# A fused decoder layer: the gate's weight tile is allocated behind the identity instead of ahead of the expert stage's work tiles

### Which function is being tuned?

```python
for j in range(C):                      # C = 2
    gate = xt @ Wg[j] + bg[j]           # 8 logits, the best 6 kept, softmax
    h = einsum('th,nhe->nte', xt, Wup) + bup              # "up"
    h = silu(einsum('nte,nef->ntf', h, Wsw) + bsw) * h    # "switch"
    eo = einsum('nte,neh->nth', h, Wdn) + bdn             # "down"
    out = einsum('nth,tn->th', eo, w[:, :N])
    ...                                 # the same with two shared experts
    xt = res + out
```

### Which lines change?

The tile `w_gate` of 240 fp32r elements per partition (4 x 2 x 16 + 112), 960 bytes, is allocated behind `ident`. The eight tiles that stood behind it, from `rows` to `ident`, start 960 bytes lower in each partition; `row_space` and all that follows stay where they were. The three weight tiles ahead of it, 65,536, 28,672 and 65,536 bytes per partition, stay too. No instruction is added or removed.

```diff
         w_up = [sb(f"w_up_{s}", [P, UNITS, KT, E], F32R) for s in ("hi", "lo")]
         w_sw = [sb(f"w_sw_{s}", [P, 1 + N, ET, E], F32R) for s in ("hi", "lo")]
         w_dn = [sb(f"w_dn_{s}", [P, UNITS, ET, H], F32R) for s in ("hi", "lo")]
-        w_gate = sb("w_gate", [P, KT * C * 16 + 112], F32R)
         rows = sb("rows", [P, H], F32R)
         wt = sb("wt", [P, S], F32R)
         wb = sb("wb", [P, WB, S])
         h = sb("h", [P, ET, S])
         hp = [sb(f"h_{s}", [P, ET, S], F32R) for s in ("hi", "lo")]
         gp = [sb(f"g_{s}", [P, ET, S], F32R) for s in ("hi", "lo")]
         stage = sb("stage", [P, STAGES, PIECE])
         ident = sb("ident", [P, P], F32R)
+        w_gate = sb("w_gate", [P, KT * C * 16 + 112], F32R)
         row_space = sb("row_space", [64, S])
```

### What does the profiler show before the change?

How to read it: one execution, slowest core, us unless ns; L and a number is a source line. 1 busy time by engine, 2 the same in 40 slices (tenths; PEclk the granted TensorE clock), 3 DMA queues, 4 the chain that set the end, 5 groups by cost and what they waited for, 6 DMA issues and landing times.

```text
span 1477.0 us, 18738 instructions
## 1 busy us (share of the span) xinstructions
PE 1397.8 (95%) x6856; PEld 1127.8 (76%) x6856; DVE 868.4 (59%) x1938; ACT 537.9 (36%) x1185; POOL 182.1 (12%) x200
## 2 busy tenths in 40 slices
PE   7889989988998869999999999999999999999997
PEld 5667867876876657888888888888888888888885
DVE  5666576576667659755456545547454555544655
ACT  2783585287279235323122113213123212212321
POOL 2322131132122125500000000000000000000000
PEclk9999989999999979999999999999999999999999
DMA  7613740770382044300011100010200101100100
GB/s 262 188 36 108 228 108 30 219 195 23 113 249 58 1 130 129 101 29 29 15 58 58 43 0 11 33 57 1 89 12 1 37 9 56 65 37 1 34 10 28
DMA packets 50988, 106.75 MB, mean 72 GB/s; under 512 B 6049, under 2 KB 11937, under 8 KB 49233
## 3 DMA queue, kind: packets, MB, share of 16 engines
q1 hardware_dynamic: 50896, 105.56, 23.5%
HBM read 73.99 MB, written 31.56 MB: 71 GB/s over the span
## 4 chain that ended last, share of the span: by engine, by line
PE 62%; DVE 1%; ACT 0%; DMA 0%; issue 0%; SPq 0%; POOLq 0%; POOL 0%; DVEq 0%
PE acc L1343 24%; PE ring L1272 24%; PE ring L1332 12%; PE ring L1296 1%; PE ring L1319 1%; PE acc L1389 1%; PE acc L1362 0%; DMA stage<-in_Wsu 0%; PE ring L1414 0%; DVE stats L1543 0%; DVE stage L1539 0%; DVE h_lo L1484 0%; DVE g_lo L1503 0%; DVE h L1497 0%; SPq L1128 0%
## 5 line engine op out<-in xcount | busy, mean ns | idle before, releaser
L1245 ACT ACTIVATE ring<-ring,b_sw 128x512 f32<-128x512 f32 x128 | 84.7, 662 | 386.1 <-PE ring L1332 386.0
L1497 DVE TENSOR_TENSOR h<-h,ring 128x512 f32<-128x512 f32 x128 | 87.5, 684 | 215.8 <-ACT ring L1245 215.8
L1272 PE MATMUL ring<-x_parts_hi,w_up_hi 128*128 128x512 f32 x512 | 201.6, 394 | 1.5 <-DVE w_up_lo L1455 1.1
L1272 PE MATMUL ring<-x_parts_lo,w_up_hi 128*128 128x512 f32 x512 | 200.4, 391 | 0.0
L1272 PE MATMUL ring<-x_parts_hi,w_up_lo 128*128 128x512 f32 x512 | 199.6, 390 | 0.0
L1231 ACT ACTIVATE h<-ring,b_up 128x512 f32<-128x512 f32 x128 | 88.3, 690 | 216.2 <-PE ring L1272 199.2
L475 ACT ACTIVATE a_probs<-a_probs,a_ntop 128x512 f32<-128x512 f32 (+3 forms) x256 | 140.6, 552 | 29.1 <-DVE a_ntop L812 25.4
L808 DVE CUSTOM_DVE_ANT_0 a_probs<-a_s,a_dist 128x512 f32<-128x512 f32 (+3 forms) x256 | 110.2, 486 | 59.8 <-PE a_s L662 58.7
L1483 DVE CAST h_hi<-h 128x512 fp32r<-128x512 f32 x128 | 54.5, 426 | 128.2 <-ACT h L1231 128.2
L1272 PEld LDWEIGHTS ring<-x_parts_hi,w_up_hi 128*128 128x128 f32 x512 | 96.3, 188 | 23.5 <-DVE w_up_lo L1455 1.8
L1272 PEld LDWEIGHTS ring<-x_parts_hi,w_up_lo 128*128 128x128 f32 x512 | 96.4, 188 | 20.6
(11 more groups left out here) (213 smaller groups left out, 2711.7 us busy)
## 6 DMA issues: line engine op xcount, KB each, us to landing
qk_parts<-a_nat SPq DMA_DIRECT2D x32, 512.0 KB, 3.0
a_stack_q<-qk_parts SPq DMA_DIRECT2D x48, 256.0 KB, 5.1
a_stack_k<-qk_parts SPq DMA_DIRECT2D x48, 256.0 KB, 6.5
wb<-expert_weights SPq DMA_DIRECT2D x48, 256.0 KB, 3.4
a_probs_t<-in_xt SPq DMA_DIRECT2D x4, 1024.0 KB, 5.0
a_x<-in_x SPq DMA_DIRECT2D x4, 1024.0 KB, 8.4
x_rows<-a_x SPq DMA_DIRECT2D x16, 256.0 KB, 6.2
stage<-x_rows SPq DMA_DIRECT2D x16, 256.0 KB, 4.7
```

Of the source, the lines that this page charges most:

```text
L1245: act.activation(z[:], z[:], ACT.Silu, bias=b_sw[:, sw_of(u), m:m + 1]).then_inc(s_silu, 1)
L1272: mm = pe.matmul(bank(c, (f"h{m}", u))[:], w_up[a][:, u, k, m * P:(m + 1) * P], xt[b][:, k, :], start=(k == 0 and n == 0), stop=(k == KT - ...
L1497: dve.tensor_tensor(h[:, m, :], h[:, m, :], bank(c, (f"z{m}", u))[:], ALU.mult).then_inc(s_zread, 1)
```

### How long did it take before?

| what | value |
|---|---|
| median of three runs | 1479.13 us (1477.08 to 1479.23) |
| time of the profiled execution | 1478.71 us |
| its span | 1477.0 us |
| mean granted TensorE clock | 0.980 |
| TensorE matmul busy | 1397.8 us, 95% |
| VectorE busy | 868.4 us, 59% |
| ScalarE busy | 537.9 us, 36% |

### What was predicted before the run?

TensorE's matmul pitch in the gapless expert stage was taken as the bound. Gains of 8.9 us and perhaps 1.3 us, less some tenths hidden, made about 9 us off 1,479 us: 1,470 us, range 1,466 to 1,480 us.

### Faster or slower?

Faster: a run takes 0.86% less time than it did.

| what | before | after |
|---|---|---|
| median | 1478.32 us, 4 runs (1477.08 to 1479.23) | 1465.27 us, 4 runs (1464.26 to 1466.06) |
| ratio | | 0.9914, 95% interval 0.9898 to 0.993 |
| span of the profiled execution | 1477.0 us | 1463.6 us |
| TensorE matmul busy | 1397.8 us | 1383.7 us |
| mean granted TensorE clock | 0.980 | 0.979 |

The change takes 13.1 us off the median and 13.4 us off the span.

The account below looks back on a forecast made before the run.

Parts of the forecast that it names:

- The end is set by the pitch of the matmuls: Expert stage from 1000 us: TensorE has no gap, so other engines' or DMA gains and losses there do not count.
- What sets up and switch apart is where the streamed tile lies: Expert stage: same shapes and operand order, so a streamed tile 960 bytes off costs switch 5.8 ns a matmul.
- The rival: Switch and down groups: pitch hangs on something else, such as other engines; time stays 1,478 to 1,479 us, chance 0.25.
- the way to slower: Switch and down: tiles at equal offsets collide, 2,304 matmuls lose 3 ns each, 1,486 us; chance of slower 0.07.
- the size of the sum: Whole expert stage: 8.9 us from 1,536 matmuls, perhaps 1.3 us from 768 more; about 9 us off 1,479 us.
- a badly placed streamed tile: Switch and g-streaming down, 768 matmuls each: 960 bytes off costs 5.8 ns a matmul, 8.9 us together.
- a badly placed stationary one: Second-choice down, weights streamed against stationary g: 768 matmuls may gain 229.2 less 227.5 ns each, 1.3 us.
- the 227.5 ns of up: Up in the expert stage: streams x_parts, already at a multiple of 2,048 bytes, 24 matmuls in 5.46 us.
- The attention's 226.4 ns: Attention, where every tile was said to lie on a round address: 11 pitches take 2.49 us.
- a part hidden in the first pass: First pass of the expert stage, where weights are awaited: waiting hides some tenths of the gain.

### Why the time fell, and why the prediction fell short

**The cause.** TensorE reads two tiles at once in the expert stage: while it streams one through a matmul, it loads the stationary one of the next. The pitch, from the start of one matmul to the start of the next, depends on how far apart the two lie in the partition. When the streamed activations lay 960 bytes, modulo 2,048, from the weights, a 128x512 matmul had a pitch of 233.3 ns; at an offset of 0 it has 226.7. The change takes that offset away for switch and down. TensorE is busy without a gap from 571 us to its last matmul, so every nanosecond of pitch comes off the time: 1478.32 to 1465.27 us.

The overlap can be seen in the timeline of the kernel before. Its PEld row, 1049 to 1060 us:

```profile
1049.10 0.19 PEld L1343 LDWEIGHTS acc<-g_hi,w_dn_lo 128*128 128x128 f32 x1
1049.33 0.19 PEld L1343 LDWEIGHTS acc<-g_hi,w_dn_hi 128*128 128x128 f32 x1
```

Its PE row in the same stretch:

```profile
1049.09 0.39 PE L1343 MATMUL acc<-g_lo,w_dn_hi 128*128 128x512 f32 x1
1049.33 0.39 PE L1343 MATMUL acc<-g_hi,w_dn_lo 128*128 128x512 f32 x1
```

Each weight load starts with a matmul, lasts 0.19 us and ends before the next matmul; the load's own duration (187 to 188 ns) is the same at both pitches. The Trainium skill, page "TensorE: Matmul & The Clock Gate", section "Step-by-step: what each phase is for", gives TensorE two independent read ports and says: "Loading the next tile's weights doesn't steal SBUF read bandwidth from the running matmul." The measurement differs, for some placements: with the same loads, moving one of the two tiles changes the pitch by 6.7 ns, and moving both by 64 bytes changes nothing (1464.94 us). That it is the load that holds the stream up is argued from this and from the overlap; no run took the loads away.

**"The end is set by the pitch of the matmuls" was right.** From the down at 571.7 us to the last matmul on the chain the kernel lost 13.4 us and the span 13.4 us. Ahead of it, the stage's first up starts 1.2 us earlier in the changed kernel, and that is gone by 571.7 us; behind it nothing moved.

**"What sets up and switch apart is where the streamed tile lies" was right, as a distance and not as an address.** The prediction named both. With every tile of the kernel moved by 64 bytes the time stayed at 1464.94 us and each pitch at 226.7 ns, so a round address is not it. With h, wb and stage 64 bytes off but the tiles of up, switch and down at 0 and 1,024, the kernel took 1463.26 us, so the tiles of the other engines are not it. With only the high and low parts of h back at 960, switch alone returned to 233.3 ns and the kernel took 1470.98 us. And with the gate tile at its old place but 1,024 bytes long it took 1465.58 us: the move as such is not needed.

**The rival, that the pitch hangs on what other engines do meanwhile, was wrong:** VectorE is busy for 868 us in both kernels, and the time fell. So was the way to slower, that tiles at equal offsets collide: of all that ran, none was faster than equal offsets.

**The step that failed is the size of the sum.** It put a badly placed streamed tile at 5.8 ns a matmul, a badly placed stationary one at 1.7, up at nothing, and then took off 1.2 us. Four terms, each pitch from the chains of before and after, times all matmuls of the kind:

| matmuls | forecast | measured |
|---|---|---|
| switch, 768 | 5.8 ns each, 4.5 us | 6.67 ns, 5.1 us |
| down with g streamed, 768 | 5.8 ns each, 4.5 us | 6.67 ns, 5.1 us |
| down with g stationary, 768 | 1.7 ns each, 1.3 us | 2.5 ns, 1.9 us |
| up, 1,536 | none | 0.83 ns, 1.3 us |

The forecast took the 227.5 ns of up, 24 in 5.46 us, for the pitch of well-placed tiles. But up was itself slowed: its first six matmuls behind a slow switch start 230 ns apart and only the later ones 226.7, and the average hid it. The timeline of TensorE in the kernel before, with an up from 1017.94 to 1020.68 us and its seventh matmul at 1019.32:

```profile
1017.94 0.39 PE L1272 MATMUL ring<-x_parts_hi,w_up_hi 128*128 128x512 f32 x1
...
1019.32 0.39 PE L1272 MATMUL ring<-x_parts_hi,w_up_hi 128*128 128x512 f32 x1
...
1020.68 0.39 PE L1343 MATMUL acc<-g_hi,w_dn_hi 128*128 128x512 f32 x1
```

The attention's 226.4 ns, which the prediction also had, was nearer the floor of 226.7; with it in place of 227.5 the forecast's own terms would have given some 12.8 us. Then the 10.2 us that its terms do give were cut to 9 for a part hidden in the first pass. Some tenths were indeed hidden, but no more: 24 matmuls of switch and 24 of down run ahead of 571 us at the faster pitch, 0.3 us in all, and TensorE then waits longer by about as much.

The measured column adds up to 13.4 us, and that it meets the span's difference to the tenth is chance. By the starts of the matmuls from 571.5 us to the last, 13.5 us were gained: the four kinds gave 5.0, 4.9, 1.9 and 1.2 us, 13.0 in all; the other 0.5 us came from products that the forecast left out, those with the identity (0.2 us, for the identity's tile moved as well), with the bias rows (0.2) and with the gate's weights (0.1).

**What stays open.** Which part of the memory or of the read path makes the distance matter wasn't found. With activations streamed against weights, offsets of 0 and 1,024 gave 226.7 ns a matmul, 64 gave 230.0 on average and 229.0 in the last six of a switch, 128 gave 232.9 to 233.3, and 960 gave 233.3. With the identity stationary and x streamed, 256 gave 226.7 once three matmuls behind a slow down had passed, and 960 gave 233.4. With g stationary and the weights streamed, 128 gave 232.9, but 960 gave 229.2. Taken as the streamed tile's place less the stationary one's, that last case is 64 past a multiple of 1,024, and its pitch is that of the streamed tile at 64, so the sign of the distance plays a part. But x against the identity at 960 has the same difference and gave 233.4, so the distance by itself does not settle the pitch, and what else does is not shown. Within one tile the stationary slices lie 512 bytes apart (128 columns of 4 bytes) and no pitch follows the slice, so a period of 512 bytes would fit, but no run had a whole tile at 512. Why up keeps a slower pitch for some matmuls behind a slow group is open as well.

### What carries over to other kernels?

Where TensorE is busy without a gap and has the same shape in several groups, compare their pitches in the chain of waits (time over count); a group that is slower than its like at an equal granted clock is a lead, worth 0.9% here. Look at single starts too, as an average hides matmuls that a slow group ahead has held up. Try the tiles that TensorE reads, streamed and stationary, at distances that are multiples of 1,024 bytes, and pad or move the small tile that breaks it: here, with fp32r tiles and a weight load for each matmul, 64 bytes of padding were worth 0.8%. In an experiment that moves a tile, write down where each tile behind it lands: two runs here moved a second tile by their pads and looked like proof of the wrong theory.

### What did the runs show of the hardware?

- At a granted clock of 1.00 (2.4 GHz) the fast pitch of 226.7 ns is 544 cycles and the slow one of 233.3 ns is 560, for 512 columns. With activations streamed at an offset of 960 the cost is the same 16 cycles in each of the 12 or 24. At other offsets single matmuls differ in a fixed turn, by the starts in the trace: 229, 232 and 226 ns with g stationary at 960, and 229 to 230 and 237 to 238 ns with g streamed at 128.
- The Trainium skill, page "SBUF — State Buffer", section "Specifications (TRN2)", names lines of 16 bytes. The offsets of 64, 128 and 960 bytes are all multiples of 16 and cost 2.3 to 6.7 ns a matmul, so the distance between two tiles matters here on a coarser scale than those lines.
- A slow group reaches into the next: the first six matmuls of an up behind a slow switch start 230 ns apart, the rest 226.7.
- The position of tiles that TensorE does not read cost nothing: with h, wb and stage 64 bytes off, 1463.26 us against 1465.27.
